# Expert results added to the output in DRAM by indirect transfers, in a fused window attention, row attention and expert kernel

### Which function is being tuned?

```python
x = x + window_attention(group_norm(x))               # 8x8 windows, shifted, 12 heads
t = to_tokens(x)                                      # (16, 256, 96)
t = t + row_attention(layer_norm(t))                  # rows of 256 tokens, causal and local, 6 heads
t = t + experts(layer_norm(t))

def experts(x, gate_w, gate_b, w1, b1, w2, b2):
    scores = jnp.einsum('bsd,de->bse', x, gate_w) + gate_b
    probs = jax.nn.softmax(scores, axis=-1)
    topk_vals, topk_idx = jax.lax.top_k(probs, 2)
    mask = jnp.sum(jax.nn.one_hot(topk_idx, 4, dtype=probs.dtype), axis=-2)
    masked = probs * mask
    masked = masked / (jnp.sum(masked, axis=-1, keepdims=True) + 1e-09)
    h = jax.nn.gelu(jnp.einsum('bsd,edh->ebsh', x, w1) + b1[:, None, None, :], approximate=False)
    y = jnp.einsum('ebsh,ehd->ebsd', h, w2) + b2[:, None, None, :]
    return jnp.einsum('bse,ebsd->bsd', masked, y)
```

### Which lines change?

The output is first filled with attention's tokens by one store of `x_all`, issued by SyncE once attention is done. VectorE's last step of a chunk becomes a copy from PSUM to `moe_final`. GpSimd then issues four indirect transfers for the chunk, one for each unit of 128 tokens: each row of `moe_final` (96 fp32) is added in DRAM to the output row whose number stands in `row_of`, which an iota fills once. GpSimd waits for `residual_stored` before its first transfer and for all transfers at the end. SyncE no longer stores chunk results; its loop is written out.

```diff
+    out_rows = out.rearrange("b h w c -> (b h w) c")
+    row_of = sb("row_of", [P, UNITS], U32)
...
     def dve_final(v, c, k):
         at_least(v, q["out_ps"], c + 1)
-        at_least(v, stored[k], 16 * ((c - k) // 2))
-        v.tensor_tensor(final[k][:], x_all[:, bass.ds(CT * c, CT), :],
-                        out_bank[:, 0:CT * C].rearrange("p (j c) -> p j c", j=CT),
-                        ALU.add).then_inc(q["final_ready"], 1)
+        at_least(v, stored[k], 16 * CT * ((c - k) // 2))
+        v.tensor_copy(final[k][:], out_bank[:, 0:CT * C].rearrange("p (j c) -> p j c",
+                                                                   j=CT)).then_inc(q["final_ready"], 1)
...
         count_above(pool, nc.gpsimd, 1)
+        nc.gpsimd.iota(row_of[:], [[PER_IMAGE * P, B], [1, PER_IMAGE]], channel_multiplier=PER_IMAGE).then_inc(
+            rows_set, 1)
+        pool.wait_ge(rows_set, 1)
+        pool.wait_ge(residual_stored, 16)
+        for c in range(CHUNKS):
+            pool.wait_ge(q["final_ready"], c + 1)
+            for j in range(CT):
+                u = CT * c + j
+                nc.gpsimd.indirect_dma_start(out_rows, bass.IndirectOffsetOnAxis(ap=row_of[:, u:u + 1], axis=0),
+                                             final[c % 2][:, j, :], None,
+                                             compute_op=ALU.add).then_inc(stored[c % 2], 16)
+        for k in range(2):
+            pool.wait_ge(stored[k], 16 * CT * (CHUNKS // 2))
...
-    def store_output(sp, c, k):
-
-        at_least(sp, q["final_ready"], c + 1)
-        images = CT // PER_IMAGE
-        sp.dma_start(out_v[:, bass.ds(images * c, images), :],
-                     final[k][:].rearrange("p (b i) c -> p b (i c)", i=PER_IMAGE)).then_inc(stored[k], 16)
+    def store_residual(sp):
+
+        sp.wait_ge(s["attention_done"], B)
+        sp.dma_start(out_v[:], x_all[:].rearrange("p (b i) c -> p b (i c)", i=PER_IMAGE)).then_inc(residual_stored, 16)
 
     def sync_program(sp):
         store_gates(sp, 0)
         load_spread(sp, 0, 0)
         load_spread(sp, 1, 1)
-        store_output(sp, 0, 0)
+        store_residual(sp)
         store_gates(sp, 1)
-        load_spread(sp, 2, 0)
-        store_output(sp, 1, 1)
-        load_spread(sp, 3, 1)
-        with sp.Fori(1, CHUNKS // 2 - 1) as cc:
-            for k in range(2):
-                store_output(sp, 2 * cc + k, k)
-                load_spread(sp, 2 * cc + k + 2, k)
-        store_output(sp, CHUNKS - 2, 0)
-        store_output(sp, CHUNKS - 1, 1)
-        for k in range(2):
-            sp.wait_ge(stored[k], 16 * (CHUNKS // 2))
+        for c in range(2, CHUNKS):
+            load_spread(sp, c, c % 2)
+        sp.wait_ge(residual_stored, 16)
```

More of the change, by code:

```diff
@@ L24 @@
 F32R = mybir.dt.float32r
+U32 = mybir.dt.uint32
 ALU = mybir.AluOpType
@@ L130, in build @@
         layers = [window_attention(nc, sb, sem, s), row_attention(nc, sb, sem, s)]
+        s["attention_done"] = layers[1]["q"]["x_ready"]
         whole_program(nc, s, setup, layers, experts(nc, sb, sem, s, out))
@@ L1767, in experts @@
     stored = [sem(f"moe_stored{k}") for k in range(2)]
+    rows_set, residual_stored = sem("moe_rows_set"), sem("moe_residual_stored")
     GSTEPS = 7
```

### Where does the old version spend its time?

The page is one execution under the profiler, slowest core; times in us unless marked ns, Lnnn a source line. Parts: engine busy times, 40 slices in busy tenths (PEclk is TensorE's granted clock), DMA queues, the critical chain, the costliest instruction groups (busy, mean ns, idle before and its releaser), DMA issues.

```text
span 421.4 us, 14640 instructions
## 1 busy us (share of the span) xinstructions
PE 372.8 (88%) x5454; PEld 271.6 (64%) x5454; DVE 303.0 (72%) x748; ACT 278.6 (66%) x647; POOL 136.0 (32%) x327
## 2 busy tenths in 40 slices
PE   3767899999999877998888988799999999999995
PEld 1434566676666655676666666688656777777773
DVE  1885888888888756566677763748696777777775
ACT  1465776776767356577777763467866777777773
POOL 7024335444453343465655532860110000000000
PEclk9999999999999999999999965789999999999999
DMA  7135221312222332553333310330005031230300
GB/s 213 32 67 129 60 59 44 70 39 56 57 56 56 39 42 57 59 77 73 58 74 75 63 34 0 77 76 1 19 9 153 14 94 26 68 93 0 93 19 19
DMA packets 58983, 24.77 MB, mean 59 GB/s; under 512 B 53300, under 2 KB 57802, under 8 KB 58183
## 3 DMA queue, kind: packets, MB, share of 16 engines
q1 hardware_dynamic: 58586, 24.19, 26.4%
q0 software_dynamic: 96, 0.07, 0.2%
q10 hardware_dynamic: 268, 0.08, 0.1%
HBM read 10.06 MB, written 1.68 MB: 28 GB/s over the span
## 4 chain that ended last, share of the span: by engine, by line
PE 62%; DVE 16%; ACT 9%; issue 6%; DMA 5%; POOL 1%; ACTq 0%; DVEq 0%; POOLq 0%
PE score_banks L1829 5%; PE image_banks L662 5%; PE score_banks L1826 4%; PE image_banks L1235 4%; PE score_banks L1827 4%; PE score_banks L721 3%; PE score_banks L1815 3%; DVE negmax L852 3%; PE score_banks L1816 3%; PE score_banks L1817 3%; PE image_banks L1800 2%; PE bank L1280 2%; PE bank L756 2%; PE bank L739 2%; PE score_banks L688 2%
## 5 line engine op out<-in xcount | busy, mean ns | idle before, releaser
L1978 DVE TENSOR_TENSOR hidden_lo<-hidden,hidden_hi 128x512 fp32r<-128x512 f32 x96 | 65.6, 685 | 22.6 <-ACT hidden_hi L1882 22.4
L1880 ACT ACTIVATE hidden<-score_banks 128x512 f32<-128x512 f32 x64 | 38.3, 598 | 24.9 <-PE score_banks L1817 19.2
L1829 PE MATMUL score_banks<-hidden_lo,w_hi 128*96 128x512 f32 x96 | 39.1, 407 | 2.3 <-DVE hidden_lo L1978 2.3
L1826 PE MATMUL score_banks<-hidden_hi,w_hi 128*96 128x512 f32 x96 | 39.1, 408 | 0.6 <-ACT hidden_hi L1882 0.6
L956 POOL TENSOR_TENSOR stack<-qk,ones 128x192 f16<-128x192 f32 x32 | 16.4, 513 | 71.8 <-DVE qk L893 70.9
L1827 PE MATMUL score_banks<-hidden_hi,w_lo 128*96 128x512 f32 x96 | 38.6, 402 | 0.0
L1882 ACT ACTIVATE hidden_hi<-score_banks 128x512 fp32r<-128x512 f32 x64 | 38.0, 593 | 0.0
L852 DVE TENSOR_REDUCE negmax<-score_banks 128x12 bf16<-128x768 f32 x32 | 30.4, 951 | 2.2 <-PE score_banks L688 1.5
L1880 ACT ACTIVATE hidden<-bank 128x512 f32<-128x512 f32 x32 | 19.1, 598 | 17.7 <-PE bank L1817 16.1
L808 ACT ACTIVATE probsT<-score_banks 128x384 f32<-128x384 f32 x32 | 15.6, 489 | 22.8 <-PE score_banks L721 22.8
L721 PE MATMUL score_banks<-perm,probs 128*128 128x128 f32 x192 | 28.6, 286 | 0.0
(11 more groups left out here) (214 smaller groups left out, 976.7 us busy)
## 6 DMA issues: line engine op xcount, KB each, us to landing
xT_all<-gate_scratch SPq DMA_DIRECT2D x8, 768.0 KB, 5.2
x_all<-in_x SPq DMA_DIRECT2D x4, 384.0 KB, 8.0
out<-moe_final SPq DMA_DIRECT2D x8, 192.0 KB, 2.0
qkT<-stack SPq DMA_TRANSPOSE x64, 2.8
w<-in_w SPq DMA_DIRECT2D x1, 579.0 KB
w<-in_w SPq DMA_DIRECT2D x1, 576.0 KB, 6.4
w_qkv<-in_w_qkv SPq DMA_DIRECT2D x2, 144.0 KB, 7.0
perm<-in_permutations SPq DMA_DIRECT2D x1, 256.0 KB, 2.9
```

What stands on the lines that cost most here:

```text
L1826: pe.matmul(y, w2_hi[:, m, :], hidden_hi[m % HBUF][:], start=(i == 0), stop=False)
L1829: last = pe.matmul(y, w2_hi[:, m, :], hidden_lo[m % HBUF][:], start=False, stop=(i == HC - 1))
L1880: nc.scalar.activation(hidden[m % 2][:], h_bank[m % HBUF], ACT.Gelu)
L1978: v.tensor_tensor(hidden_lo[m % HBUF][:], hidden[m % 2][:], hidden_hi[m % HBUF][:], ALU.subtract).then_inc(q["hidden_lo"], 1)
```

### What were the times without the change?

| | |
|---|---|
| time, median of 3 | 416.63 us (416.28 to 419.77) |
| profiled execution, its own time | 423.21 us |
| profiled execution, span | 421.4 us |
| TensorE busy | 372.8 us (88%) |
| VectorE busy | 303.0 us (72%) |
| ScalarE busy | 278.6 us (66%) |
| GpSimd busy | 136.0 us (32%) |
| chain that ended last | TensorE 62%, VectorE 16%, ScalarE 9%, issue 6%, DMA 5% |

### Did it help?

New time over old: 1.0219, so slower.

| | before | with the change |
|---|---|---|
| median, 10 executions each | 419.82 us | 430.47 us |
| ratio of undisturbed executions | 1 | 1.0219 (95% interval 1.0165 to 1.0273) |
| profiled execution, its own time | 423.21 us | 428.17 us |
| profiled execution, span | 421.4 us | 426.4 us |
| start of VectorE's last step to the end of the span | 3.0 us | 13.1 us |

Some executions of either kernel are disturbed and run over 1.5% longer than its fastest; the ratio leaves them out, the medians do not. The ratio is worth 6.9 to 11.4 us on a kernel of 418 us, at best estimate 9.2 us; the medians lie 10.65 us apart. The prediction had 5.0 us more and a range of up to 427.0 us, and 430.47 us lies above it. It started from 416.63 us, the median of three executions; ten executions beside the changed kernel's gave 419.82 us for the kernel before.

A forecast was written before the change was run, and what follows sets the result against it. TensorE was taken to bound the chunks, 16.6 us each, leaving only the end exposed: 1.2 us per issue plus 2.6 us landing, 7.4 us in place of about 2.4, so 416.6 + 5.0 = 421.6 us, range 418.6 to 427.0.

The forecast's parts named there:

- place and sign: Loss at the program's end, behind the last copy, 5.0 us more; slower by over 1% given 0.65.
- TensorE paces the chunks, so GpSimd's transfers and the 1.5 MB store cost nothing there: Expert stage: TensorE sets the pace, one chunk every 16.6 us; four transfers per chunk fit, the store delays nothing.
- The copy in place of the add saves nothing on the path: VectorE's last step of each chunk, a 548 ns add: a copy of the same block saves little, off the path.
- The loss lies at the end, behind the last VectorE step: End of the program: four GpSimd transfers behind the last copy replace one store, 5.0 us more.
- Each issue costs 1.2 us, four 4.8 us: GpSimd's four last issues, one after another: estimated 1.2 us each, with SyncE's 0.40 us as floor.
- From the last issue's end to the landing 2.6 us, and then the program is over: Behind the last chunk's fourth issue: 2.6 us to its landing, with nothing counted after it.
- The plain store of before costs about 2.4 us: 0.40 for the issue and 2.0 from there to landing: End of the kernel before: one store, issued in about 0.40 us, landing 2.0 us after issue; about 2.4 us.
- Forecast for the time from the first issue to the end: End of the program: issues plus landing take 7.4 us in place of about 2.4, so 5.0 us more.
- the starting point: Time of the whole kernel before the change, taken as 416.6 us, to which 5.0 us was added.
- a landing like that of GpSimd's early loads: Last transfers at the end landing in 5.6 to 7.4 us; said to lie above the range, no own chance.

### Why was the prediction wrong: place and sign held, an issue was priced too low and the program's end was left out?

The kernel became about 9.2 us slower (ratio 1.0219, interval 1.0165 to 1.0273) because its last chunk's result now leaves by four indirect adding transfers of GpSimd instead of one plain store of SyncE, with nothing left to run beside them, and because GpSimd then closes its program with a DRAIN, the instruction with which each engine ends its part, of 2.9 us: from the start of VectorE's last step to the end of the span 13.1 us pass instead of 3.0. That the loss lies there was shown by giving only the last chunk its old add and plain store back, with 28 indirect transfers and the store of all tokens kept: the stretch fell to 3.0 us and the ratio to 1.0031 (0.9977 to 1.0085). GpSimd's DRAIN was in that run too, 2.6 us, but had ended at 418.1 us, before SyncE's store had landed.

The 10.1 us are made up so, each from the two traces: from VectorE's last step to the first issue 0.84 us in place of 0.59; issuing 7.1 in place of 0.4; from the last issue's end until the waiting engine is past its wait 1.8 in place of 1.6; from there to the end 3.3 in place of 0.4, of which GpSimd's DRAIN is 2.92 and SyncE's 0.013.

Step by step:

- *TensorE paces the chunks, so GpSimd's transfers and the 1.5 MB store cost nothing there.* Right. From the first to the last of VectorE's eight final steps 116.5 us pass with the change and 116.2 without, though GpSimd is busy 52.5 us of it instead of 2.7 and the DMA share is 0.32 instead of 0.20. The Trainium skill ("GPSIMD Engine Reference", section Key points) says that GpSimd shares SBUF interfaces with VectorE and contends with its instructions of two SBUF inputs. VectorE's subtraction of two SBUF tiles took 691 ns beside the transfers and 686 ns before, hardly more. GpSimd's issues took 1.54 to 2.32 us in the chunks and 1.54 to 1.55 us in the last chunk, where VectorE had finished; this would fit the page, but many issues in the chunks took 1.54 us too, and no run here separates VectorE's part.
- *The copy in place of the add saves nothing on the path.* Right: 551 ns for 548.
- *The loss lies at the end, behind the last VectorE step.* Right, and the sign with it.
- *Each issue costs 1.2 us, four 4.8 us.* Too small. An issue takes 1.54 us and the next starts 0.30 us behind it; the four take 421.25 - 414.16 = 7.1 us. This is 2.3 us of the miss. With the adding left out of the indirect transfers an issue took 0.96 us, spaced by 1.27 us.
- *From the last issue's end to the landing 2.6 us, and then the program is over.* This step failed most: 5.15 us pass, 2.55 us more than forecast. The landing itself was priced too high: GpSimd is past its wait for it after 1.8 us. What was put at nothing is the program's own end: 3.3 us more pass, and 2.92 of them are the DRAIN with which GpSimd closes. It took 0.96 us when GpSimd had issued 8 transfers for the chunks instead of 32, and 2.59 us with 28. So the transfers of the earlier chunks, which cost nothing while they run, are part of its price. With the final wait moved from GpSimd to SyncE the DRAIN ran beside the landing, and the stretch fell from 13.1 to 11.3 us. Why a DRAIN grows so is open.
- *The plain store of before costs about 2.4 us: 0.40 for the issue and 2.0 from there to landing.* The sum is right by luck. The 2.0 us count from the start of the issue and so hold the 0.40 already; what fills the rest is the 0.4 to 0.5 us between landing and end.

Forecast for the time from the first issue to the end was 7.4 us in place of 2.4; by rows it was 12.2 us (414.16 to 426.4) in place of 2.4, near twice the loss. The two misses, 2.3 us for the issues and 2.55 behind them, are the difference.

The time missed by more than that: 430.47 us for a forecast of 421.6. Of these 8.9 us 3.2 are the starting point, 416.6 us from three executions, where ten gave 419.82; the other 5.7 are the change, 10.65 us between the medians instead of 5.0. The change alone, by the ratio laid on 416.6 us, would have ended near 426 us, inside the range.

What the parts of the change cost at the end, each from one trace: one plain direct transfer by GpSimd instead of SyncE's store makes the stretch 4.6 us instead of 3.0; adding in DRAM makes it 6.3 us; four indirect transfers of 128 rows instead of the one direct transfer make it 13.1 us. The last step, which does no more than name by an index what a plain access pattern names too, is 6.8 of the 10.1 us: 5.9 us more of issuing and 2.0 us more at the program's end, less 1.1 us of landing. How much of it is the index and how much the number of transfers was not separated. The order matters a little: without the adding the four indirect transfers cost 5.6 us more than the direct one (10.2 against 4.6). Of the direct plain transfer the Trainium skill ("DMA: Bandwidth & Descriptors", section Anatomy of one DMA — SWDGE (gpsimd) path) gives 2.0 us plus the bytes at 436 GB/s; for 192 KB this is an estimate of 2.45 us, and the trace has 2.3 us from issue to landing. With the adding the trace has 4.0 us for the same bytes, and there the measurement decides.

The prediction put a landing like that of GpSimd's early loads, 5.6 to 7.4 us, above its range. By its own sum such a landing gives 424.6 to 426.4 us, still under the upper end of 427.0 us. No landing was like that.

### What carries over to other kernels?

Price the last transfer of a program separately from the others: four issues that cost next to nothing in each of seven chunks, beside a busy TensorE, added 6.7 us in the one chunk that stood alone, and what all of them left to GpSimd's DRAIN came on top. Add issue spacing times count, the landing behind the last issue, and the waiting engine's own way to the end, its DRAIN included, and read each from a trace of the same form. Where results must be added in DRAM, use one direct transfer if an access pattern can name the rows, let the last chunk go by a plain store of SyncE, and let GpSimd be through with its waits and its DRAIN before that store lands; where GpSimd must issue last, leaving the last wait to SyncE saved 1.8 us here.

### What was not expected of the hardware?

- An adding indirect transfer of 128 rows of 384 bytes held GpSimd for 1.54 us, a plain one for 0.96 us; the direct adding transfer of four times the bytes took 1.20 us and the direct plain one 0.73 us. Here the issue, and not the data, set the price of the indirect form.
- Adding in DRAM lengthened issue to landing for 192 KB from 2.3 to 4.0 us.
- Behind the last packet of GpSimd's indirect transfers 3.8 to 3.9 us passed before the program ended, with or without the adding. GpSimd's closing DRAIN was 2.92 us of it. Its length went with the number of transfers that GpSimd had issued for the chunks: 0.96 us for 8, 2.59 for 28, 2.92 for 32, while SyncE's DRAIN took 0.013 us.
